# Routing inside attention: one scatter of a chunk under way instead of two

**Profile.** One profiled execution on the slowest core, in us unless ns is written; L12 is line 12 of the kernel. 1 busy time (PEld: TensorE's weight loads), 2 busy tenths in 40 slices (PEclk: granted clock), 3 DMA queues, 4 the chain that ended last, 5 costly groups with the idle time before them and its releaser, 6 DMA issues. The chain is left out here.

```text
span 5469.0 us, 111021 instructions
## 1 busy us (share of the span) xinstructions
PE 4865.7 (89%) x39176; PEld 2463.9 (45%) x39176; DVE 4140.4 (76%) x5059; ACT 3066.5 (56%) x5260; POOL 1116.9 (20%) x1152
## 2 busy tenths in 40 slices
PE   6479999999999999999999988636899977999998
PEld 3223333333333333333333346514566655666666
DVE  4489999998999998999899043357666456888777
ACT  1048878787788887778778612101222224555553
POOL 0000012102112021110211120154331003444443
PEclk8679999999999999999999699959999988999999
DMA  5434323222222222222221017622210021111000
GB/s 184 123 102 146 128 74 108 76 78 80 72 78 73 79 71 76 69 74 77 73 72 53 21 56 233 220 80 72 61 53 24 1 91 54 29 29 29 28 27 18
DMA packets 237043, 422.57 MB, mean 77 GB/s; under 512 B 36746, under 2 KB 141211, under 8 KB 236433
## 3 DMA queue, kind: packets, MB, share of 16 engines
q1 hardware_dynamic: 189680, 341.85, 20.6%
q0 software_dynamic: 30048, 66.76, 3.9%
q10 hardware_dynamic: 16896, 8.39, 0.7%
HBM read 324.51 MB, written 129.17 MB: 83 GB/s over the span
## 5 line engine op out<-in xcount | busy, mean ns | idle before, releaser
L956 DVE TENSOR_REDUCE attn_mpart<-attn_ps_max 128x2 f32<-128x1024 f32 x2048 | 2468.6, 1224 | 199.8 <-PE attn_ps_max L1007 169.9
L821 ACT ACTIVATE attn_probs<-attn_ps_exp 128x512 f32<-128x512 f32 x4096 | 2233.1, 597 | 543.7 <-PE attn_ps_exp L1023 332.0
L1023 PE MATMUL attn_ps_exp<-attn_quer,attn_keys 54*128 54x512 f32 x4096 | 1562.2, 462 | 57.7 <-issue 24.1
L1007 PE MATMUL attn_ps_max<-attn_keys,attn_quer 54*128 54x512 f32 x4096 | 1514.7, 469 | 109.8 <-DVE attn_mpart L956 61.7
L1038 PE MATMUL attn_ps_out<-attn_probs,attn_vals 128*32 128x256 f32 x16384 | 1358.6, 404 | 11.0 <-ACT route_o L826 9.1
L1023 PEld LDWEIGHTS attn_ps_exp<-attn_quer,attn_keys 54*128 54x128 f32 x4096 | 635.4, 190 | 952.4 <-ACT attn_probs L821 805.3
L1007 PEld LDWEIGHTS attn_ps_max<-attn_keys,attn_quer 54*128 54x128 f32 x4096 | 611.6, 192 | 179.4 <-DVE attn_mpart L956 122.6
L1038 PEld LDWEIGHTS attn_ps_out<-attn_probs,attn_vals 128*32 128x32 f32 x16384 | 327.9, 109 | 768.2 <-issue 478.9
L577 POOL DMA_INDIRECT x_rows<-route_pay,route_now x256 | 252.2, 985 | 412.0 <-DMA x_rows<-route_pay,route_now 329.3
L1576 POOL DMA_INDIRECT ra_rows<-y_rows,slots x256 | 255.0, 996 | 369.2 <-DVE ra_total L1743 297.8
L1647 PE MATMUL ra_psO<-ra_vals,ra_probT 128*128 128x256 f32 x1152 | 283.3, 393 | 34.0 <-DVE ra_probT L1821 32.3
(11 more groups left out here) (367 smaller groups left out, 5405.6 us busy)
## 6 DMA issues: line engine op xcount, KB each, us to landing
attn_keys<-k_laid SPq DMA_DIRECT2D x256, 304.0 KB
attn_vals<-v_aug SPq DMA_DIRECT2D x128, 512.0 KB
attn_keys<-k_laid SPq DMA_DIRECT2D x256, 128.0 KB
x_rows<-attn_zeros POOLq DMA_DIRECT2D x16, 1280.0 KB, 10.5
exp_x<-x_rows SPq DMA_DIRECT2D x64, 320.0 KB
exp_w1w<-in_w SPq DMA_DIRECT2D x64, 256.0 KB
y_rows<-exp_y SPq DMA_DIRECT2D x64, 256.0 KB
q_laid<-proj_parts SPq DMA_DIRECT2D x32, 256.0 KB
```

The costliest lines, as they stand in the source:

```text
L821: act.activation(probs[k % 2][:, j, :], ps_exp[bank_of(g, n)][:, :], ACT.Exp).then_inc(exp_done, 1)
L956: dve.tensor_reduce(mpart[i][:, kb, TC * pair + tile::TC * NPR], ps_max[buffer][:, :, :], AX, ALU.max).then_inc(unit_read, 1)
L1007: mm = pe.matmul(ps_max[buffer][:, h, :], quer[at % NG][half(h), pair, tile * P:(tile + 1) * P], keys[at % 2][half(h), pair, kb * CH:(kb + ...
L1023: pe.matmul(ps_exp[bank_of(g, n)][:, :], keys[g % 2][half(h), pair, k * P:(k + 1) * P], quer[g][half(h), pair, :], start=True, stop=True). ...
```

**Starting point.**

| what | value |
|---|---|
| time, median of 3 runs | 5490.03 us (5486.6 to 5495.65) |
| profiled execution, its own time | 5470.67 us |
| its span | 5469.0 us |
| PE busy | 4865.7 us (89%) |
| DVE busy | 4140.4 us (76%) |
| ACT busy | 3066.5 us (56%) |
| POOL busy | 1116.9 us (20%) |
| scatters, issuing (L577) | 256, 252.2 us busy, 985 ns each |
| POOL idle before them | 412.0 us |

**Reference program.**

```python
score = jnp.einsum('bhsd,bhnd->bhsn', q, k) / scale + bias[None]
attn = jax.nn.softmax(score, axis=-1)
out = jnp.einsum('bhsn,bhnd->bhsd', attn, v)
...
topk_idx, topk_w = _route(x, gate_weight, e_bias)
...
xe = jnp.zeros((E, CAP, H), x.dtype).at[sorted_e, pos].set(tok_sorted, mode='drop')
```

**Patch.** The wait ahead of scatter i is for scatter i-1 to have landed, where it was for scatter i-2. The scatters alternate between two semaphores as before, and the constants in the wait follow from that. The wait for all 32 at the end stays.

```diff
@@ -799,10 +799,11 @@
                     weights_and_places(pool, link, r, r.ranks[:, 0, :, :], r.ranks[:, 1, :, :]).then_inc(pos_set, 1)
                     hold(pool, slots_set, c, pool_passed)
                     link(pool.tensor_copy(slots[:, bass.ds((c - 1) * TC, TC), :], r.now[:, :, :]))
-                    def two_under_way(i):
-                        if i >= 2:
-                            hold(pool, scattered[i % 2], SENT // 2 * (c - 1) + 16 * (i // 2), pool_passed)
-                    send_rows(pool, r, x_rows, scattered, two_under_way)
+
+                    def one_under_way(i):
+                        if i >= 1:
+                            hold(pool, scattered[(i - 1) % 2], SENT // 2 * (c - 1) + 16 * ((i + 1) // 2), pool_passed)
+                    send_rows(pool, r, x_rows, scattered, one_under_way)
                     for i in range(2):
                         hold(pool, scattered[i], SENT // 2 * c, pool_passed)
                     assert link.n == POOL_LINKS, link.n
```

**After the run.** The kernel now needs 0.73% more time.

| what | before | after |
|---|---|---|
| time, median of 10 runs | 5488.03 us (5471.42 to 5500.93) | 5527.09 us (5512.36 to 5548.26) |
| profiled execution, its own time | 5470.67 us | 5533.63 us |
| POOL idle before the scatters | 412.0 us | 951.6 us |
| DVE waits for POOL ahead of the statistics | none | 110.4 us in 6 waits |

The kernel became slower by 39 us; the ratio is 1.0073, 95% interval 1.0055 to 1.0091. The two profiled executions differ by 63 us: the one before was quicker than all ten timed runs of its kernel (5471 to 5501 us).

A forecast was written before the change was run, and what follows sets the result against it. TensorE and VectorE were taken to share attention's bound (PE busy 388, DVE 382 of 400 us), with GpSimd a link in a loop; six turns 11 us late make 66 us, rounded to 60: 5550 us, range 5484 to 5670.

The forecast's parts named there:

- GpSimd's scatters close a loop with about 155 us of room: Attention stage: GpSimd has 155.5 us for a chunk's 32 scatters, 4.86 us each, before VectorE waits for it.
- What a scatter takes alone: Chunks routed inside attention: some 5.2 us per scatter, 166 us for 32, 11 us late in each of six turns.
- A gain could only come from less contention with the key and value loads: Attention stage: those loads bound nothing the rows show, so no gain was counted; chance of faster 0.04.
- Nothing is caught up: Attention stage: once VectorE stops and TensorE's two score buffers fill, lateness stays, both engines being over 95% busy.

**Why the prediction was right, and what it had wrong.**

The main cause of the outcome: with one scatter under way, the 32 scatters of a chunk take about 175 us where GpSimd has 155 us before VectorE must wait for it. In each of six turns VectorE stands still for 18.4 us on average, 110.4 us in all, and TensorE behind it. The changed kernel took 5527 us against 5488, 39 us more, the balance of this loss and of a gain of some 38 us in TensorE's clock.

- **That GpSimd's scatters close a loop with about 155 us of room: shown.** With half of each chunk's scatters one at a time, VectorE never waited and nothing was lost (5439 us, less than before). With all of them one at a time and the loop's room widened by some 17 us, the time was that of before (ratio 0.9979, 0.9954 to 1.0005). And with the scatters as before and GpSimd kept busy behind them for 71 and for 106 us a chunk, 216 us more of waits cost 220 us more (the second is one run). The room itself, which the prediction read in one chunk as 155.5 us, was 154 to 161 us in the six turns of the changed kernel.
- **What a scatter takes alone: mis-sized.** The prediction estimated "a mix of some 5.2 us", 11 us late a turn and 66 in all. Measured were 5.5 us, with about 3.0 us in quiet stretches and 6 to 9 beside the key and value loads. As only the excess over the room counts, the 0.3 us that were missing made it 18.4 us a turn and 110 in all. Up to the last chunk the trace indeed shows 104 us lost.
- **The prediction ruled out a gain: "A gain could only come from less contention with the key and value loads, and those bound nothing that these rows show". Wrong, this is the step that failed.** The change has a gain of about 38 us in the last routed chunk, which has nobody behind it in the loop. With one scatter under way in that chunk alone the kernel took 5440 us against 5479 of before beside it (ratio 0.9923, 0.9899 to 0.9947); with one under way in the six ahead of it and two in the last, 5572 us (ratio 1.0167, 1.0124 to 1.0211). So the change in its two parts is about +94 and -38 us; their sum, 56, lies near the measured 39 and 63 in the traces. What is gained is, in the main, TensorE's clock: attention's last stretch ran at a mean of 0.69 before and at 1.00 after, 144 and 105 us for the same 943 matmuls. A small part comes before the clock falls: in the 40 us from 10 us behind the first scatter on, both at 1.00, TensorE did 310 matmuls before and 364 after, which at the rate of after is some 6 us of the 39 (an estimate). In all four kernels with two scatters under way throughout that stretch the clock was 0.55 to 0.69, in all three with one it was 1.00, whatever the waits ahead.
- **"Nothing is caught up" once VectorE has had to wait: held inside the loop**, where 110 us of waits left 104 us of loss. A second, smaller gain is likely there: with the first half of each chunk's scatters one at a time a turn takes 348.8 us, where it takes 352.3 before and 354.6 in the kernel with only the last chunk one at a time, whose loop is that of before. In the trace of before, four of the six chunks in the loop show a dip of the granted clock some 20 us after the first scatter (at 1253, 1949, 2304 and 2659 us), behind pauses of 1 to 4 us in ScalarE and VectorE. Over all eight traces such a dip stands in 18 of 24 chunks with two under way there and in none of 24 with one. So pauses and dips go with the pace; by which way dense scatters hold up the other engines was not isolated.

The forecast of 5550 us had the right sign and the right mechanism for the loss. That its number came so near to 5527 was luck, as two errors partly cancelled: the loss was 110 us of waits and not 66, and a gain of some 40 us had been ruled out. Not settled is why two scatters under way bring TensorE's clock down. No trace names what the throttle reacts to; what they show is the order: ScalarE and TensorE slow down (151 matmuls in the 20 us ahead of the fall, 176 with one under way), then the clock falls, and it does not come back before attention ends. Nor need it fall in every execution: of the 26 runs of the kernel before beside the experiments, one took 5447.65 us at a granted clock of 0.936 over the span, which is that of the kernels with the gain; it has no trace.

**What to carry to other kernels.**

A wait on an engine that is mostly idle is priced by the room of its loop: take the time from its first serial step to the point where a busy engine waits for it, and only the excess costs, but then once a turn and in full. Near the edge of the room a small error weighs much: a scatter of 5.5 us in place of 5.2 turned 11 us of lateness a turn into 18. And pace can be right in one turn and wrong in the next: here one transfer under way pays where nobody waits (the last chunk, 38 us), and two under way pay where the loop would run over.

**What the hardware showed beyond what was expected.**

TensorE's clock, once down, stayed at its lower level until attention ended, 65 to 140 us in the five traces where it fell in the last stretch, while the profile has the engine busy all the time (20.00 of 20 us at 0.50 in the kernel before, ScalarE 12.27). Whether it fell went with how densely GpSimd sent its indirect DMAs. With 32 of them in 54 us, two under way, the clock fell as they ended in two traces, and some 18 and 38 us ahead of their end in two others; with the same 32 in some 105 us, one under way, it stayed at 1.00. From the first of these DMAs to the fall TensorE had no idle stretch of more than 0.8 us. What had changed was the number of matmuls it got done (151 in 20 us against 176), which the share of busy time hides.
